# Eighteen wide identity products on TensorE, and the second group's norms ahead of the first choice

## The edit

The products of the identity with itself at TensorE's start go from 6 to 11. A new entry W in TensorE's table multiplies the identity again: four times after the eighth tile's logits, three times after the ninth's. Their results go to a bank that is overwritten by G0. On TensorE, T9 and L8 come ahead of G0 and X0. On ScalarE, tiles T8 to T11 and L8 come ahead of the first two staged tiles, S0 and S1. On VectorE, N6 comes ahead of the first choice.

```diff
-WARM_UP = 6
+WARM_UP = 11

 FILL_PE = [
-    "T0 L0 T1 T2 T3 T4 L1 T5 L2 T6 L3 L4 T7 L5 L6 L7 T8 G0 X0 T9 T10 U0 L8 L9",
+    "T0 L0 T1 T2 T3 T4 L1 T5 L2 T6 L3 L4 T7 L5 L6 L7 W4 T8 T9 L8 W3 G0 X0 T10 U0 L9",
 FILL_ACT = [
-    "T2 L1 T3 L2 T4 L3 T5 T6 L4 T7 L5 L6 L7 C0 S0 S1 T8 T9 T10 T11 L8 G0 L9 T12 T13 L10 L11 S2 L12 T14 L13 S3 T15 "
+    "T2 L1 T3 L2 T4 L3 T5 T6 L4 T7 L5 L6 L7 C0 T8 T9 T10 T11 L8 S0 S1 G0 L9 T12 T13 L10 L11 S2 L12 T14 L13 S3 T15 "
 FILL_DVE = [
-    "R0 R0 N6 R0 R0 R0 R0 P0 R0 R0 P1 P2 N0 U0 N1 N2 U1",
+    "N6 R0 R0 R0 R0 R0 R0 P0 R0 R0 P1 P2 N0 U0 N1 N2 U1",

             pe.wait_ge(consts_made, 4)
-            for _ in range(WARM_UP):
-                pe.matmul(bank[2].rearrange("p (a t) -> p a t", t=P), ident[:, :],
-                          ident[:, :].unsqueeze(1).to_broadcast([P, 4, P]), start=True, stop=True)
+            def keep_warm(n):
+                for _ in range(n):
+                    pe.matmul(bank[2].rearrange("p (a t) -> p a t", t=P), ident[:, :],
+                              ident[:, :].unsqueeze(1).to_broadcast([P, 4, P]), start=True, stop=True)
+            keep_warm(WARM_UP)

+                    elif kind == "W":
+                        keep_warm(j)
```

## What the kernel has to compute

```python
x = x + attention(layernorm(x))      # x: 8 x 512 tokens, 256 wide; only the first 16 rows of each
                                     # sequence are attended, 3 steps; elsewhere attention adds `ob`
h = layernorm(x)                     # 4096 tokens = 32 tiles of 128
logits = h @ router_weight.T         # 32 experts
scores = sigmoid(logits)
# 4 groups of 8 experts, the best 2 groups by their top two, then the top 4 experts of a token
# weights = scores of the chosen, normalised, times 2.5
mixed  = sum_k w_k * down_ek(silu(gate_ek(h)) * up_ek(h))     # expert width 128
shared = sdown(silu(sgate(h)) * sup(h))                       # width 256, every token
x = x + mixed + shared
```

## The kernel as it stood

| what | before |
| --- | --- |
| median of 3 runs | 438.93 us |
| profiled execution | 442.45 us, span 440.7 us |
| granted TensorE clock, mean | 0.928 |
| 0 to 11 us: TensorE busy, VectorE busy, granted clock | 6.90, 3.67, 1.00 |
| 11 to 22 us | 5.45, 8.75, 0.54 |
| 22 to 33 us | 7.18, 7.64, 0.50 |
| 33 to 44 us | 9.16, 10.31, 0.87 |
| 44 to 55 us | 8.38, 10.49, 1.00 |
| 55 to 66 us | 9.92, 9.97, 1.00 |

### One profiled run, no edit

One profiled execution on the slowest core, in us unless ns is written; L12 is line 12 of the kernel. 1 busy time (PEld: TensorE's weight loads), 2 busy tenths in 40 slices (PEclk: granted clock), 3 DMA queues, 4 the chain that ended last, 5 costly groups with the idle time before them and its releaser, 6 DMA issues.

```text
span 440.7 us, 9481 instructions
## 1 busy us (share of the span) xinstructions
PE 369.8 (84%) x2380; PEld 298.5 (68%) x2380; DVE 303.8 (69%) x1097; ACT 238.7 (54%) x612; POOL 300.7 (68%) x438
## 2 busy tenths in 40 slices
PE   6468799999889897799949999999999999999300
PEld 2354566666436564688839899999989989998200
DVE  3769997945996855368614468885467856887857
ACT  1554593588373746557725566665556656665200
POOL 5513888687878888587878777777777756665400
PEclk9558999999989999899988999999999999999855
DMA  6991223522229959678955975662899899898795
GB/s 163 234 333 57 97 109 115 179 109 97 107 100 390 394 204 295 193 249 272 297 191 172 273 235 162 188 181 97 253 293 338 256 313 307 284 318 247 269 326 199
DMA packets 47034, 98.01 MB, mean 222 GB/s; under 512 B 8698, under 2 KB 30847, under 8 KB 45697
## 3 DMA queue, kind: packets, MB, share of 16 engines
q1 hardware_dynamic: 33968, 62.70, 46.3%
q0 software_dynamic: 12720, 34.62, 21.1%
q10 hardware_dynamic: 288, 0.03, 0.1%
HBM read 53.93 MB, written 44.57 MB: 224 GB/s over the span
## 4 chain that ended last, share of the span: by engine, by line
PE 53%; DMA 8%; POOL 8%; DVE 8%; issue 4%; ACT 1%; SPq 1%; POOLq 0%; DVEq 0%; ACTq 0%
PE two_banks L1196 25%; PE two_banks L1209 12%; PE two_banks L1183 7%; POOL slots_dram L757 6%; PE two_banks L1020 4%; DMA loopb<-slots_dram 4%; DVE x_sb L1820 3%; DMA slots_dram<-loopb,slot_i 2%; PE two_banks L1071 2%; DMA gu_w<-pairs_dram 1%; DMA pairs_dram<-routing,loopb 1%; PE two_banks L975 1%; POOL pause L761 1%; POOL pairs_dram L767 1%; DVE gu_w L1369 1%
## 5 line engine op out<-in xcount | busy, mean ns | idle before, releaser
L757 POOL DMA_INDIRECT slots_dram<-loopb,slot_i x128 | 129.1, 1009 | 50.0 <-issue 27.5
L1196 PE MATMUL two_banks<-routing,staged_w 128*128 128x128 f32 x1096 | 147.7, 279 | 0.0
L1196 PEld LDWEIGHTS two_banks<-routing,staged_w 128*128 128x128 f32 x1096 | 136.1, 195 | 0.2
L1806 DVE TENSOR_TENSOR routing<-routing,two_banks 128x128 f32<-128x128 f32 x137 | 39.2, 286 | 66.8 <-ACT routing L914 60.1
L1209 PE MATMUL two_banks<-dn_w,routing 128*128 x274 | 83.3, 386 | 0.7 <-DVE routing L1806 0.7
L1846 DVE COPY staged_w<-gu_w 128x512 f32 x137 | 62.1, 454 | 15.4 <-issue 11.5
L914 ACT ACTIVATE routing<-two_banks 128x128 f32<-128x128 f32 x137 | 38.0, 278 | 59.4 <-PE two_banks L1196 59.1
L1020 PE MATMUL two_banks<-gu_w,sgu_w 128*128 128x512 f32 (+1 forms) x128 | 62.1, 616 | 3.6 <-DVE loopb L1603 2.8
L1183 PE MATMUL two_banks<-ident,loopb 128*128 128x128 f32 x274 | 53.8, 279 | 10.5 <-DMA loopb<-slots_dram 9.5
L909 ACT ACTIVATE routing<-two_banks 128x256 f32<-128x256 f32 x137 | 52.0, 380 | 14.0 <-PE two_banks L1183 13.8
L767 POOL DMA_INDIRECT pairs_dram<-routing,loopb x44 | 45.8, 1040 | 17.6 <-issue 15.8
(11 more groups left out here) (304 smaller groups left out, 502.2 us busy)
## 6 DMA issues: line engine op xcount, KB each, us to landing
loopb<-slots_dram SPq DMA_DIRECT2D x137, 128.5 KB, 4.3
routing<-pairs_dram SPq DMA_DIRECT2D x14, 512.0 KB, 4.9
loopb<-pairs_dram SPq DMA_DIRECT2D x10, 512.0 KB, 5.6
slots_dram<-blank SPq DMA_DIRECT2D x33, 136.0 KB, 27.6
gu_w<-in_gate_up SPq DMA_DIRECT2D x2, 2048.0 KB, 10.8
gu_w<-pairs_dram SPq DMA_DIRECT2D x8, 512.0 KB, 7.2
gu_w<-in_gate_up SPq DMA_DIRECT2D x6, 512.0 KB, 5.3
x_sb<-in_x SPq DMA_DIRECT2D x2, 1024.0 KB, 14.6
```

The costliest lines, as they stand in the source:

```text
L757: pool.indirect_dma_start(out=slots_dram, out_offset=bass.IndirectOffsetOnAxis(ap=slot_i[:, at:at + 1], axis=0), in_=xg[:, r, :] if n < TT ...
L1196: ins = pe.matmul(bank[2 + u % 2][:, m * P:(m + 1) * P], staged_w[:, u % 2, c, m * I:(m + 1) * I], xT[:, u % 2, c, :], start=(c == 0), sto ...
L1806: dve.tensor_tensor(hid[:, u % 2, 0:I], silu[:, u % 2, 0:I], bank[2 + u % 2][:, I:2 * I], ALU.mult).then_inc(hid_ready, 1)
```

## Expected

VectorE, almost full from 36.79 to about 66 us, was to carry a shift of the first choice nearly whole to the end. Weighing a 1.2 us gain against ranks about 1 us late, it predicted 437.9 us, range 435.6 to 440.3.

## On the chip

The kernel now needs 1.3% more time.

The changed kernel is slower: 446.47 us against 440.53 us (medians of ten runs each), a ratio of 1.0134 with an interval of 1.0087 to 1.018, so 5.9 us. The profiled execution of the changed kernel took 446.55 us (span 444.8 us), that of the kernel before 442.45 us.

What follows compares the result with a forecast made beforehand.

Steps and rivals of the forecast that it cites:

- Five more products end near 13.5 us, ahead of the first tile, and cost nothing: TensorE's start: five added wide products end near 13.5 us, before the first tile at 14.68 us, closing the gap to 1.2 us.
- The sum took 0.9 us a product: TensorE's start: a record costs half of G0's 0.9 us at full clock, so a two-record wide product costs about 0.9 us.
- If the clock holds, the logits end near 24 us: Case after TensorE's early products, a little likelier: last logits end near 24 us instead of 27.34 us; gain 1.2 us.
- The second group's norms wait 1.5 us for GpSimd, and the choice starts near 26.7 us: VectorE before the first choice: norms, now first, wait about 1.5 us; choice starts near 26.7 us, gaining 1.2 us, no more.
- If the clock falls, the four products take some 5 us, three more 2.7 us, and the ranks come about 1 us late: Case on TensorE before the first ranks: thin tile work lowers the clock, logits end as before, G0 takes 1.8 us.
- The step that failed: VectorE, almost full from 36.79 to about 66 us: a shift of the first choice should reach the end nearly whole.
- the less likely of the two: The case of a clock falling again in the thin tile work; both cases held nearly even, the holding clock a little likelier.
- The strongest way to the other side, 442 us: the clock stays low through most of the products and the ranks come 3 to 4 us late: Counter-case on TensorE before the first ranks: most of the seven products at 1.8 us each; the kernel takes 442 us.

## Looking back

### Why the prediction was wrong

The prediction was 437.9 us, with 435.6 to 440.3 as its range, and "slower by over 0.5%" at 0.13. That was a gain of 1.0 us on the 438.93 us of the first three runs of the kernel before; ten runs put that kernel at 440.53 us, so 1.6 us of the distance comes from the base. Against that base the kernel became 5.9 us slower (ratio 1.0134, interval 1.0087 to 1.018).

**The main cause.** Seven wide identity products stand in TensorE's program ahead of the first ranks (the products that VectorE needs to write the slots of the first eight tiles), and they take longer than the waits they fill. Without them, and with all the rest of the change, the kernel took 0.9981 of the time before (0.9928 to 1.0035). With only the last three left out, 1.0025; with those three moved behind the ranks, 1.0046. Most of the loss thus hangs on the products that stand ahead of the first ranks, not on the five early products (alone: 0.9977) or the new order. That it works through the late ranks and not only through a clock that falls later is likely, not shown apart: with the three products moved, both the delay of the ranks and the fall of the clock at the first shared down product were gone.

**The sum of it, start to start on TensorE.** From the last logits batch to the ranks the change took 13.72 us (23.97 to 37.69), the change without the seven products 11.92 us (23.28 to 35.20). The seven products occupied 5.60 and 2.66 us, 8.26 together. They took back 6.46: waits that vanished, and later work at the full clock (the first shared gate product took 1.88 us instead of 3.78). So 1.80 us of the 2.49 us between the two kernels' ranks came from this, and 0.69 us from a clock that had fallen earlier in that execution.

**Point by point.**

- "Five more products end near 13.5 us, ahead of the first tile, and cost nothing": they cost nothing, but ended at 14.09 us. The sum took 0.9 us a product, where the first six had taken 1.15 us each (6.90 us). The first tile's turn still waited 0.23 us for its input, not for them.
- "If the clock holds, the logits end near 24 us": the condition failed. The clock fell near 17 us among the thin tile products, and the last logits ended at 26.58 us, 0.76 us earlier than before.
- "The second group's norms wait 1.5 us for GpSimd, and the choice starts near 26.7 us": it was 1.68 us of waiting, and 27.03 us. This start no longer mattered: the scan that ends the choice began 0.90 us earlier than before, and then VectorE stood 1.97 us until TensorE had multiplied the ranks.
- "If the clock falls, the four products take some 5 us, three more 2.7 us, and the ranks come about 1 us late": this is the case that occurred, at the forecast size. They took 5.60 and 2.66 us, and the ranks were 0.90 us late.
- The step that failed is what was to follow from ranks that are about 1 us late. The prediction held this case the less likely of the two, and let the delay reach the end at its own size; the ranks were 0.90 us late and the end 5.9 us. In the profiled execution 0.90 us at the ranks became 3.46 us at 65.8 us and 4.32 us at the second ranks, behind falls of the clock ahead of the first shared down product (3.78 us instead of 1.99) and near 71 us. The prediction had no term for a clock that falls again behind the products that were to hold it up.
- "The strongest way to the other side, 442 us: the clock stays low through most of the products and the ranks come 3 to 4 us late": the direction was that of the outcome, the way was not. The clock came back within the four products.

**How much each part costs.** Late ranks have a price without the rest of the change: two such products put ahead of the ranks in the kernel before made them 2.55 us late and the time 0.67% longer (0.28 to 1.05%), about 3.0 us. That is about the size of the delay, but in the profiled execution the clock also fell at the first shared down product (3.45 us instead of 1.99), so it is not the price of the delay alone. For the falls of the clock the price is seen only in single executions: filling the wait ahead of the down product as well kept the clock at 1.00 there and brought the work at 62 to 66 us forward by 2.45 us, but the clock fell near 68 us (0.50 in 70 to 74 us, 0.69 in the changed kernel), and the median ratio, 1.0080 (1.0037 to 1.0122), cannot be told from that of the change.

A lag from falls of the clock need not reach the end. With the last three products left out, the first ranks came 0.80 us earlier than in the kernel before, the clock fell ahead of the down product and near 68 us all the same, and the second ranks were 2.94 us late; but the loop's first expert tile, at 178.91 us in the kernel before, was only 0.62 us late, and the ratio was 1.0025. In the changed kernel 4.32 us at the second ranks were still 4.35 us at that tile. Why the one lag was taken up and the other not, and how the 5.9 us divide between late ranks and clock, stays open.

That the longer wait ahead of the down product causes the fall there does not hold: with two products put ahead of the ranks in the kernel before, the wait was 1.61 us and the clock fell; in the kernel before itself it was 1.62 us and the clock held.

On the clock's return during the four products: the Trainium skill, page "TensorE: Matmul & The Clock Gate", in its Part 1 on the clock gate, states that the half-rate clock is the default state and that activity releases it. The trace agrees for this stretch: 0.50 in 26 to 28 us, when the products began, and 0.85 in 30 to 32 us. It does not show the half rate as the state at the start: the granted clock reads 1.00 from 0 to 11 us, and here the measurement decides.

### What to carry to other kernels

Before an engine is given filler work, add up the waits that the filler can use, at the clock that the engine will have when the filler begins, and compare with the filler: here 8.26 us of products found less than that to take back, and delayed the ranks that VectorE waited for. Put filler behind the work that others wait for, and check that the wait ahead of that work is still there (0.71 us with four products, none with seven). A higher granted clock in the filled stretch, or in the mean (0.930 against 0.928), is not the goal; the time at which the next engine is released is.

### What the runs showed of the hardware

- TensorE's program is the same up to the eighth tile's logits in the changed kernel and in the one without the seven products. In the profiled executions the clock was 0.73 in 16 to 18 us in the first and 1.00 in the second, and the last logits began 0.69 us apart. The Trainium skill, in the same page and part, says of the first slow products of a kernel that their number differs from run to run; this pair shows the like for a fall of the clock.
- From 20.31 to 26.4 us of the changed kernel TensorE's records follow each other without a break, all of tile turns and logits, and the clock was 0.50; with wide products it rose. A busy TensorE in the profile did not mean a full clock.
- A fall that was prevented at one place did not keep the clock up behind it: with the wait ahead of the down product filled, the clock was 1.00 in 50 to 66 us, 0.80 in 66 to 70 us and 0.50 in 70 to 74 us. The changed kernel, which fell at the down product, had 1.00 and 0.69 in the last two of these stretches, and the kernel before 1.00 in both.
